# Selective scan with routed experts on one core: a quarter of the B products of the last two batches moved from VectorE and GpSimd to TensorE and ScalarE

## The diff under test

In batches 2 and 3 the fourth B product of each unit is made by TensorE: w is transposed (WT, by pair), and each half (PB, two of four states) is two matmuls of 256 columns against diagonal matrices that hold B on their diagonals. ScalarE evicts w transposed (WA) and the two halves into the state buffer (PA), and writes the diagonals once a batch (BD) from B transposed (BT, BC). The diagonals lie in the fourth quarter of `bb`, which is no longer loaded for those batches. GpSimd keeps its B product only in even units of these batches; VectorE makes it in odd ones. The expert bias has one buffer in place of two, and its load is issued after the add of the tile before; the multiply of the output rows (OM) stands one chunk after its matmuls in place of two.

```diff
+CROSSED, CROSSED_BATCHES, CROSS_AHEAD = CH - 1, (2, 3), 3
-AFTER = dict(TA=1, UA=2, UC=2, GA=1, XA=1, EV=1, BA=1, OM=2,
+AFTER = dict(TA=1, UA=2, UC=2, GA=1, XA=1, EV=1, BA=1, OM=1,
...
+    for b in CROSSED_BATCHES:
+        put(CH * JT * (b - 1) + X_AT[b] + AFTER["XN"] + 1, "BT", b)
+        put(CH * JT * (b - 1) + X_AT[b] + AFTER["XN"] + 2, "BC", b)
+        put(CH * JT * b - 1, "BD", b)
+        for p in range(BP * b, BP * (b + 1)):
+            put(2 * CH * p - 3, "WT", p)
+            put(2 * CH * p - 2, "WA", p)
+        for i in range(JT * b, JT * (b + 1)):
+            for h in range(2):
+                put(CH * i + CROSSED - CROSS_AHEAD + h - 1, "PB", i, h)
+                put(CH * i + CROSSED - CROSS_AHEAD + h, "PA", i, h)
...
 def pooled(q):
-    return q >= CH and q % CH == POOLED
+    return q >= CH and q % CH == POOLED and not (q // (CH * JT) in CROSSED_BATCHES and q // CH % 2)
+def crossed(q):
+    return q // (CH * JT) in CROSSED_BATCHES and q % CH == CROSSED
...
-        ebr = sb("ebr", [P, 2, HID])
+        ebr = sb("ebr", [P, HID])
...
+            def load_expert_bias(k):
+                if k:
+                    sp.wait_ge(freed["E"], k)
+                e = sp.value_load(ek[0:1, k:k + 1], min_val=0, max_val=EXPERTS - 1)
+                sp.dma_start(ebr[:, :], exp_b[bass.ds(e, 1), :].broadcast_to([P, HID])).then_inc(l_eb, 16)
...
                     if t[0] == "EV":
                         store_expert_tile(t[1])
+                        if t[1] + 1 < ETILES:
+                            load_expert_bias(t[1] + 1)
                         if t[1] + 2 < ETILES:
                             load_expert_weights(t[1] + 2)
...
+                        if (p - 1) // BP in CROSSED_BATCHES:
+                            pool.wait_ge(filled["WT"], p - BP * CROSSED_BATCHES[0])
                         nc.gpsimd.tensor_tensor(wsb[:, :], pair(dl, p, R_DELTA), pair(ur, p, R_U), ALU.mult).then_inc(w_done, 1)
...
+            def diagonals(b):
+                act.wait_ge(freed["BT"], CROSSED_BATCHES.index(b) + 1)
+                if b == CROSSED_BATCHES[0]:
+                    act.wait_ge(wb_done, on_vector(CH * JT * b))
+                else:
+                    act.wait_ge(filled["PB"], 2 * on_tensor(CH * JT * b))
+                for tt in range(TB):
+                    for n in range(NC):
+                        last = nc.scalar.activation(diag[:, tt, n, :], ident, ACT.Copy, scale=bt[:, tt, n:n + 1])
+                last.then_inc(diag_done, 1)
...
+                    if t[0] == "WA":
+                        act.wait_ge(filled["PB"], 2 * on_tensor(2 * CH * t[1]))
+                        nc.scalar.activation(wt[:, :, :, :].rearrange("p u t c -> p (u t c)"), m[:, :],
+                                             ACT.Copy).then_inc(freed["WT"], 1)
+                    if t[0] == "PA":
+                        q, h = CH * t[1] + CROSSED, t[2]
+                        act.wait_ge(nsum_done, q - R_STATE + 1)
+                        nc.scalar.activation(st[:, q % R_STATE, h * 2 * STEPS:(h + 1) * 2 * STEPS], m[:, :],
+                                             ACT.Copy).then_inc(freed["PB"], 1)
...
             def scan(q):
                 dve.wait_ge(exp_done, q + 1)
-                if pooled(q):
+                if crossed(q):
+                    dve.wait_ge(freed["PB"], 2 * on_tensor(q + 1))
+                elif pooled(q):
...
-                    if q + 2 < CHUNKS and not pooled(q + 2):
+                    if q + 2 < CHUNKS and not pooled(q + 2) and not crossed(q + 2):
                         product(q + 2)
...
                     if t[0] == "EV":
...
+                        dve.wait_ge(l_eb, 16 * (n + 1))
-                        nc.vector.tensor_tensor(yr[:, :], m[:, 0:HID], ebr[:, n % 2, :],
+                        nc.vector.tensor_tensor(yr[:, :], m[:, 0:HID], ebr[:, :],
...
+                    if t[0] == "WT":
+                        pe.wait_ge(w_done, t[1] + 1)
+                        for u in range(2):
+                            for tt in range(TB):
+                                at = u * STEPS + tt * P
+                                last = flip(m[:, (TB * u + tt) * P:(TB * u + tt + 1) * P], wsb[:, at:at + P])
+                    if t[0] == "PB":
+                        _, i, h = t
+                        pe.wait_ge(diag_done, CROSSED_BATCHES.index(i // JT) + 1)
+                        pe.wait_ge(freed["WT"], i // 2 - BP * CROSSED_BATCHES[0] + 1)
+                        o = m.rearrange("p (n t) -> p n t", n=2)
+                        for tt in range(TB):
+                            last = mm(o[:, :, tt * P:(tt + 1) * P], wt[:, i % 2, tt, :], diag[:, tt, 2 * h:2 * h + 2, :], True, True)
...
-                        pe.wait_ge(l_e[n % 2], 32 * (n // 2 + 1))
+                        pe.wait_ge(l_e[n % 2], 16 * (n // 2 + 1))
```

More of the change, by code:

```diff
@@ L110 @@
          "CH", "B", "LG", "U", "BL", "RT", "RO", "TA", "DE", "DW", "RP", "OF", "GA", "SC", "OA", "O", "DX", "SU",
-         "OP", "LN", "XA", "Y", "BA", "BE", "DM", "EV", "OQ")
+         "WT", "PB", "BT", "BD", "OP", "LN", "XA", "Y", "BA", "BC", "WA", "PA", "BE", "DM", "EV", "OQ")
 LAST = CHUNKS + SUM + Y_AFTER + 2
@@ L197 @@
 ORDER = [t for _, ts in PLAN for t in ts]
-PE_KINDS = ("T", "U", "X", "XM", "D", "G", "RT", "XT", "E", "B", "O", "OP")
+PE_KINDS = ("T", "U", "X", "XM", "D", "G", "RT", "XT", "E", "B", "O", "BT", "WT", "PB", "OP")
 JOBS = [t for t in ORDER if t[0] in PE_KINDS]
@@ L213, in pooled, with on_tensor @@
 def pooled(q):
-    return q >= CH and q % CH == POOLED
+    return q >= CH and q % CH == POOLED and not (q // (CH * JT) in CROSSED_BATCHES and q // CH % 2)
+def crossed(q):
+    return q // (CH * JT) in CROSSED_BATCHES and q % CH == CROSSED
+def on_tensor(chunks):
+    return sum(map(crossed, range(chunks)))
 def b_loads(b, c):
@@ L223, in on_vector @@
 def on_vector(chunks):
-    return chunks - on_gpsimd(chunks)
+    return chunks - on_gpsimd(chunks) - on_tensor(chunks)
 def on_gpsimd(chunks):
@@ L276, in ssm_moe_program @@
         st = sb("st", [P, R_STATE, CW])
+        wt = sb("wt", [P, 2, TB, P])
+        bt = sb("bt", [P, TB, NC])
         bb = sb("bb", [P, STATES * STEPS])
+        diag = bb[:, CROSSED * CW:(CROSSED + 1) * CW].rearrange("p (t n c) -> p t n c", t=TB, n=NC)
         cb = sb("cb", [P, STATES * STEPS])
@@ L322, in ssm_moe_program @@
         l_e = [sem(f"l_e{s}") for s in range(2)]
+        l_eb = sem("l_eb")
         l_xr = [sem(f"l_xr{t}") for t in range(TB)]
@@ L334, in ssm_moe_program @@
         freed = {n: sem(f"freed_{n}") for n in PE_KINDS[:-1] + ("LG", "BL")}
+        diag_done = sem("diag_done")
         cleared, zeroed, const_half = sem("cleared"), sem("zeroed"), sem("const_half")
@@ L397, in load_bc @@
                 if which == 0:
+                    if c == CROSSED and b in CROSSED_BATCHES:
+                        return
                     if b and c == POOLED:
                         sp.wait_ge(pb_done, on_gpsimd(last + 1))
-                    elif b:
+                    if b:
                         sp.wait_ge(wb_done, on_vector(last + 1))
@@ L426, in load_expert_weights @@
                 sp.dma_start(ew[:, s, :, :], exp_w[bass.ds(e, 1), :, :, :].rearrange("o p k h -> (o p) k h")).then_inc(l_e[s], 16)
-                sp.dma_start(ebr[:, s, :], exp_b[bass.ds(e, 1), :].broadcast_to([P, HID])).then_inc(l_e[s], 16)
+            def load_expert_bias(k):
[3 more added lines that the diff above has]
+                sp.dma_start(ebr[:, :], exp_b[bass.ds(e, 1), :].broadcast_to([P, HID])).then_inc(l_eb, 16)
             def store_expert_tile(k):
@@ L460, in _ @@
                             load_expert_weights(k)
+                            if k == 0:
+                                load_expert_bias(0)
                     if t[0] == "XA" and t[1] + 2 < ETILES:
@@ L667, in _ @@
                         table("silu_and_others")
-                    job = {"TA": "T", "UA": "U", "XS": "X", "GA": "G", "XA": "XT", "BA": "B", "DX": "D"}.get(t[0])
+                    if t[0] == "BD":
+                        diagonals(t[1])
+                    job = {"BC": "BT", "WA": "WT", "PA": "PB", "TA": "T", "UA": "U", "XS": "X", "GA": "G", "XA": "XT", "BA": "B", "DX": "D"}.get(t[0])
                     if job:
@@ L691, in _ @@
                         last.then_inc(ua_done, 1)
+                    if t[0] == "BC":
+                        at = RANK + CROSSED * NC
+                        nc.scalar.activation(bt[:, :, :], m[:, 0:TB * SSM].rearrange("p (t s) -> p t s", t=TB)[:, :, at:at + NC],
+                                             ACT.Copy).then_inc(freed["BT"], 1)
+                    if t[0] == "WA":
[7 more added lines that the diff above has]
+                                             ACT.Copy).then_inc(freed["PB"], 1)
                     if t[0] == "XS":
@@ L697, in _ @@
                             act.wait_ge(s_bc, 16 * b)
+                            if b - 1 in CROSSED_BATCHES:
```

(10 more changed lines are left out.)

## The computation

```python
xn = layernorm(x)
u, gate = split(xn @ W_in.T)                     # 1024 channels each
u = silu(causal_conv(u, conv_w) + conv_b)
dt, B, C = split(u @ Wx.T, [32, 48])             # 16 states: B and C have 16 rows
dt, B, C = rmsnorm each
delta = softplus(dt @ Wdt.T + dt_bias)
for t in steps:                                  # state: channels x 16
    state = exp(delta_t * A) * state + (delta_t * u_t) * B_t     # the "B product"
    y_t   = sum over states of state * C_t                       # the "C product"
s = ((y + u * D) * silu(gate)) @ W_out.T
g = silu(expert_linear(xn, expert = argmax(xn @ gate_w.T + gate_b)))
out = x + s * g
```

## Baseline

| | |
|---|---|
| median of 3 runs | 567.64 us (566.0 to 568.18) |
| profiled execution | 566.43 us; span on the core 564.6 us |
| mean granted TensorE clock | 0.902 of full |
| busy: PE, PEld | 457.1 us (81%), 333.6 us (59%) |
| busy: DVE | 489.0 us (87%) |
| busy: POOL | 440.4 us (78%) |
| busy: ACT | 362.1 us (64%) |
| chunk multiply by C on POOL (L510) | 128 x 2357 ns |
| scan on DVE (L816) | 128 x 2275 ns |
| B product on DVE (L805), on POOL (L501) | 97 x 1196 ns, 31 x 2358 ns |

### Its profile

The page is one execution under the profiler, slowest core; times in us unless marked ns, Lnnn a source line. Parts: engine busy times, 40 slices in busy tenths (PEclk is TensorE's granted clock), DMA queues, the critical chain, the costliest instruction groups (busy, mean ns, idle before and its releaser), DMA issues. The chain is left out here.

```text
span 564.6 us, 7033 instructions
## 1 busy us (share of the span) xinstructions
PE 457.1 (81%) x2192; PEld 333.6 (59%) x2192; DVE 489.0 (87%) x466; ACT 362.1 (64%) x798; POOL 440.4 (78%) x229
## 2 busy tenths in 40 slices
PE   6889998989949799998988588888684665776884
PEld 5646865655726467665656475766564564664752
DVE  4776799899975988999989899998899997799982
ACT  2453729767947645877886776776957765876540
POOL 2025629999955729899967999999679999999991
PEclk9986698989988989999987799999998695878999
DMA  8538302455423983254207610011004412000011
GB/s 283 218 120 348 114 0 75 173 205 219 147 98 115 375 321 121 75 205 154 91 19 254 214 39 19 1 56 39 1 21 148 151 42 73 16 2 19 2 56 38
DMA packets 21333, 65.86 MB, mean 117 GB/s; under 512 B 2768, under 2 KB 3024, under 8 KB 19120
## 3 DMA queue, kind: packets, MB, share of 16 engines
q1 hardware_dynamic: 18192, 56.50, 28.2%
q0 software_dynamic: 2256, 8.13, 4.0%
q10 hardware_dynamic: 848, 0.79, 0.4%
HBM read 53.22 MB, written 12.19 MB: 116 GB/s over the span
## 5 line engine op out<-in xcount | busy, mean ns | idle before, releaser
L510 POOL TENSOR_TENSOR st<-st,cb 128x1024 f32<-128x1024 f32 x128 | 299.7, 2357 | 66.9 <-DVE st L816 54.7
L816 DVE TENSOR_TENSOR_SCAN st<-dA,st 128x1024 f32<-128x1024 f32 x128 | 290.1, 2275 | 17.7 <-ACT dA L612 13.3
L612 ACT ACTIVATE dA<-dl,ch 128x255 f32<-128x255 f32 x512 | 212.6, 465 | 38.3 <-DVE st L816 37.2
L1018 PE MATMUL yp<-cst,st 128*128 128x128 f32 x1024 | 145.6, 299 | 17.8 <-POOL st L510 17.8
L1018 PEld LDWEIGHTS yp<-cst,st 128*128 128x128 f32 x1024 | 131.4, 156 | 30.2 <-POOL st L510 23.0
L805 DVE TENSOR_TENSOR st<-wp,bb 128x1024 f32<-128x1024 f32 x97 | 116.0, 1196 | 3.4 <-issue 3.1
L501 POOL TENSOR_TENSOR st<-wsb,bb 128x1024 f32<-128x1024 f32 x31 | 73.1, 2358 | 4.7 <-PE yp L1018 4.7
L1015 PE MATMUL mp<-wg,xnt 128*128 128x512 f32 x128 | 64.2, 649 | 5.3 <-DVE ur L840 2.5
L1015 PE MATMUL mp<-shared,yd 128*128 128x256 f32 (+1 forms) x224 | 60.3, 421 | 7.3 <-ACT yd L722 3.5
L1015 PE MATMUL mp<-shared,xgt 128*128 128x512 f32 x120 | 56.6, 617 | 4.6 <-DMA ebr<-in_exp_b 3.8
L1015 PE MATMUL mp<-xnt,wu 128*128 128x256 f32 x224 | 54.1, 399 | 1.1 <-ACT dl L757 1.1
(11 more groups left out here) (121 smaller groups left out, 414.0 us busy)
## 6 DMA issues: line engine op xcount, KB each, us to landing
shared<-in_exp_w SPq DMA_DIRECT2D x15, 1024.0 KB, 5.1
cb<-bc_by_state SPq DMA_DIRECT2D x16, 512.0 KB, 5.7
bb<-bc_by_state SPq DMA_DIRECT2D x15, 512.0 KB, 4.7
tokens_by_expert<-xr POOLq DMA_DIRECT2D x1, 3840.0 KB, 13.1
xg<-tokens_by_expert SPq DMA_DIRECT2D x15, 256.0 KB, 5.2
ebr<-in_exp_b SPq DMA_DIRECT2D x15, 256.0 KB, 6.4
expert_rows<-yr SPq DMA_DIRECT2D x15, 256.0 KB, 2.1
shared<-in_x SPq DMA_DIRECT2D x8, 256.0 KB, 8.1
```

The source lines that it names most:

```text
L510: nc.gpsimd.tensor_tensor(st[:, q % R_STATE, :], st[:, q % R_STATE, :], cb[:, c * CW:(c + 1) * CW], ALU.mult).then_inc(cm_done, 1)
L612: last = nc.scalar.activation(dA[q % 2][:, n * STEPS + 1:(n + 1) * STEPS], dl[:, i % R_DELTA, 1:STEPS], ACT.Exp, scale=ch[:, j, at:at + 1])
L816: nc.vector.tensor_tensor_scan(st[:, q % R_STATE, :], dA[q % 2][:, :], st[:, q % R_STATE, :], 0.0, ALU.mult, ALU.add).then_inc(scan_done, 1)
L1018: return nc.tensor.matmul(o, src, ident, is_transpose=True, start=start, stop=stop, skip_group_check=True)
```

## Forecast, written ahead of the run

VectorE and GpSimd were taken to bind together in the last two batches. 567.6 - 9.6 saved + 4 for waits = 562, less 1 for the clock: 561 us, 8 times in 10 between 553 and 570.

## Timing with the edit

New time over old: 1.044, so slower.

The changed kernel takes 592.44 us (median of 4 runs, 591.46 to 594.43), the kernel before 567.91 us beside it: 1.044 times as long, with a 95% interval of 1.0405 to 1.0479. The work moved as planned, yet the time went the other way.

A forecast was written before the change was run, and what follows sets the result against it.

The forecast's parts named there:

- VectorE loses 9.6 us, GpSimd 18.9 us: Last two batches, 16 units: each drops eight products, at 1.195 and 2.358 us; VectorE, lesser saver, sets the 9.6 us gain.
- TensorE gains 29 us of matmuls, ScalarE 40 evictions of 0.585 us: Last two batches: 128 matmul instructions at 0.229 us, 29 us, on TensorE; 40 evictions, 23 us, on ScalarE.
- Both fit by their shares; I allow 2 us for late exponentials: Last two batches: TensorE to some 88%, ScalarE to some 79% busy; evictions beside softplus work delay exponentials, 2 us.
- The single bias buffer costs 2 us: Expert bias: its 6.4 us load starts only after the add before; VectorE waits at one close tile pair, 2 us.
- Multiplying the output rows a chunk earlier may cost a little: Output rows, multiplied a chunk earlier: may cost a little where TensorE is late; no size given.
- Denser work may lift the clock of the last batch, worth 1 us: TensorE's denser work may lift the 0.72 clock of the second stretch, worth 1 us.
- The other side: TensorE's in-order queue with two shared banks delays state sums, 1 us a unit over 16 units: 573 us; slower 0.22.

The follow-up runs named there:

- second dealing: Changed kernel, banks dealt by reader due time from chunk 57, nothing following jobs ScalarE reads behind table loads of chunks 62 and 85, output multiply two chunks after: 588.22 us.

## Afterwards

### Why the prediction was wrong

The main cause of the slowdown is that the new matmul jobs share two PSUM banks with all others (a job is a group of matmuls with one result). Each job waits until its bank's last user has been read, and TensorE takes its jobs in order. With 42 jobs put in between, old jobs land in a bank that a slow reader still holds: the gate matmul behind the convolution, the softplus matmul behind the next one, a diagonal product behind the norm. TensorE stands still, ScalarE waits in its own order for TensorE, and exponentials and the copy of w come late for VectorE. Two measurements carry this. The kernel before, with nothing changed but the bank of each old job from chunk 57 on, took 581.5 us in place of 567.6: 13.8 us from the dealing alone (the price of that dealing and not a share of the 24.5 us, as without the new jobs the old ones follow each other more directly). And in a pair with the products of VectorE slowed much alike (w read from SBUF, 2.14 and 2.28 us on the mean), the kernel with the new jobs took 621.5 us when they shared the two banks and 600.8 us when they had one of their own: 20.6 us, or 18.8 us when each is taken against the kernel before measured beside it. The change cost 24.5 us. That the pair's price holds for it too, where w lies in PSUM, is inferred: VectorE was idle 31.3 us in batch 2 of the changed kernel, 30.1 us with w moved and the banks shared, and 9.4 us with the bank added.

Step by step, with what the prediction said in short:

- "VectorE loses 9.6 us, GpSimd 18.9 us." Right: B products fell from 116.0 to 106.7 us on VectorE and from 73.1 to 54.5 us on GpSimd. Little of it reached the end: batch 3, where TensorE's waits for a bank are 5.8 us in place of the 18.6 of batch 2, became 1.5 us shorter, with 3.9 us less VectorE work.
- "TensorE gains 29 us of matmuls, ScalarE 40 evictions of 0.585 us." The matmuls were sized too small, 37.6 us busy; the evictions were near, 596 ns each for the 32 of the halves.
- "Both fit by their shares; I allow 2 us for late exponentials." This is the step that failed. Room there was: TensorE was busy 83% of batch 2 and 81% of batch 3, ScalarE 69% and 76%, and with the matmuls of the fourth product cut from 37.6 to 12.1 us the kernel still took 587.9 us, with its evictions cut from 19.1 to 5.8 us as well 588.3 us. But shares do not price a queue that waits for a bank. In batch 2 VectorE's idle time grew by 26.1 us, where 2 were allowed; only 6.0 us of its waits there were for exponentials.
- "The single bias buffer costs 2 us." The wait was there, the cost smaller: between 60 and 310 us VectorE waited 6.3 us in three waits for the bias, but the scan of chunk 56 came only 0.7 us later than before.
- "Multiplying the output rows a chunk earlier may cost a little." It stalled VectorE 4.8 us once, where the kernel before stalled 2.3 us, and what was late was ScalarE's SiLU and not TensorE. Yet with the multiply put back alone the kernel took 597.5 us: the bank is then held a chunk longer, and TensorE waited 11.7 us for such multiplies between 310 us and the end, where it had waited 0.5 us. It is not a separate loss that can simply be undone.
- "Denser work may lift the clock of the last batch, worth 1 us." The granted clock of batch 3 rose from 0.82 to 0.90, with TensorE busy 81% of it in place of 71%, while that of batch 2 fell from 0.96 to 0.91. What either was worth was not measured.
- The other side was named: "TensorE's in-order queue, with two shared banks, 1 us a unit over 16 units: 573 us", with a chance of 0.22 for slower. The 573 leaves out the 4 us that its own sum allows for other waits. The kind was right, the size and the path were not: the loss is not spread over units but sits in batch 2, in the few places where a channel projection, a norm or table loads hold a bank, and it travels by ScalarE's order rather than by the state sums alone. A row of the trace of before shows the kind of wait: from 310 us on TensorE already waited 5.0 us in two waits for the convolution (L840) to free a bank.

```profile
PE mp L1015 <- DVE ur L840: 5.0, 2, 2.6
```

The Trainium skill says on the page "Perfetto Trace Analysis", section "Optimizing Tensor Performance", that independent matmul groups should rotate through different PSUM banks so that evacuating one overlaps the matmuls of the next. The runs agree: one more bank was worth 18.8 to 20.6 us. They add that the order of rotation counts: the same two banks, dealt out otherwise, cost the kernel before 13.8 us.

Left open: what the change would take with a bank of its own for the new jobs and w still in PSUM was not measured, since that bank was won by moving w, which slowed VectorE. Dealing the two banks out by when their readers come due gave 596.1 us, and a second dealing, with the output multiply also put back, 588.2 us; in both, TensorE's waits for VectorE to read a bank gave way to waits for ScalarE (2.0 us of them in batch 2 of the changed kernel, 18.8 and 13.1 us in these). Whether any dealing of two banks gets below the kernel before is not known. Some 4 to 6 us of the loss are not covered by the pair; cutting the matmuls shows 4.5 us, but the two need not be the same.

### What to carry to other kernels

Before adding a matmul job to a queue of shared banks, write down for each old job which job it follows in its bank before and after, and who reads that one and when; a convolution, a norm or an eviction behind table loads as predecessor costs the whole wait, and a busy share shows nothing of it. A stall in TensorE's order is paid again on the engine that evicts in order, and there it holds up unrelated work. When an experiment has to move an operand to free a resource, run the control that moves the operand alone: here, with w moved in both, the bank of its own was worth some 20 us (600.8 against 621.5 us), though the kernel with it was slower than the changed kernel (592.4 us).

### What the runs showed of the hardware

The same product of VectorE took 1.20 us on the mean with w in PSUM. With w in SBUF, in the kernel that gives the new jobs a bank of their own, it took 2.28 us on the mean, and GpSimd's multiply by C went from 2.36 to 2.775 us at the same time. One such product ran while GpSimd waited for a DMA, and it took 1.19 us:

```profile
341.82 1.19 DVE L880 TENSOR_TENSOR st<-xnt,bb 128x1024 f32<-128x1024 f32 x1
...
345.45 2.35 POOL L553 TENSOR_TENSOR st<-st,cb 128x1024 f32<-128x1024 f32 x1 [4.63 <-DMA cb<-bc_by_state]
```

So it is the company of GpSimd and not the operand's place alone that costs. The mean hides a wide spread, 1.19 to 12.26 us, and in these rows it matters which engine began first. A product that began 0.2 us before GpSimd's multiply took 1.19 us, and the multiply 3.21. One that began within a run of six GpSimd instructions, one right after the other, lasted until 1.1 us after the last of them:

```profile
406.31 1.19 DVE L880 TENSOR_TENSOR st<-xnt,bb 128x1024 f32<-128x1024 f32 x1
406.53 3.21 POOL L553 TENSOR_TENSOR st<-st,cb 128x1024 f32<-128x1024 f32 x1 [3.77 <-DVE st L893]
...
489.53 4.66 POOL L553 TENSOR_TENSOR st<-st,cb 128x1024 f32<-128x1024 f32 x2
491.15 12.26 DVE L880 TENSOR_TENSOR st<-xnt,bb 128x1024 f32<-128x1024 f32 x1
...
497.67 4.66 POOL L553 TENSOR_TENSOR st<-st,cb 128x1024 f32<-128x1024 f32 x2
```

The Trainium skill says on the page "SBUF — State Buffer", section "Who interferes with whom", that a VectorE instruction with two SBUF inputs contends with a GpSimd instruction that reads SBUF; the trace agrees, with the numbers above.

After TensorE had stood idle 4.85 us, the gate matmul of eight instructions took 6.41 us in place of 3.60; the granted clock over 348.5 to 354.8 us was 0.57 (most of it at the lower of the two levels, 1.2 GHz), and 1.00 over the like matmul of the kernel before.
